# Loads of the attention sums one group ahead, one subtraction in another stage, two copies on ScalarE

## The edit

SyncE asks for the loads of group k+1, not k, in a slot. `attend` on VectorE loses the subtraction from the rows in `big` (it is made in HYP's `front`, as an instruction of its own with a wait behind it) and two small copies, which ScalarE makes in a new function `weights`; GpSimd waits for both before it gathers into a buffer again. On VectorE the sum's scan comes ahead of the scales, on ScalarE `keep_sums` ahead of `biased`.

```diff
@@ SyncE, GAT
-                if 0 <= s - SUMS_AFTER < NG:
-                    load_for_sums(sp, group(s - SUMS_AFTER))
+                if 0 <= s + 1 - SUMS_AFTER < NG:
+                    load_for_sums(sp, group(s + 1 - SUMS_AFTER))
@@ GpSimd, gathers of GAT
                     pool.wait_ge(GAT["taken"], G.g - (UNROLL - 1))
+                    pool.wait_ge(GAT["weights"], G.g - (UNROLL - 1))
@@ ScalarE, GAT
+            def weights(G):
+                rows_in.wait(act, "GAT", G)
+                rs = cols4(big, G, GROUP * ROW).rearrange("p (t c) -> p t c", c=ROW)
+                rd = rows_r[G.place].rearrange("p (t c) -> p t c", c=ROW)
+                S_.copy(cols4(sc_s, G, 16).rearrange("p (t c) -> p t c", c=4), rs[:, :, D:ROW])
+                S_.copy(cols4(sc_d, G, 16).rearrange("p (t c) -> p t c", c=4), rd[:, :, D:ROW]).then_inc(GAT["weights"], 1)
...
                     G = group(s)
+                    weights(G)
                     deviations(G, GAT, W8)
...
+                if 0 <= k - 4 < NG:
+                    keep_sums(group(k - 4))
                 if 0 <= k - 1 < NG:
                     biased(group(k - 1))
-                if 0 <= k - 4 < NG:
-                    keep_sums(group(k - 4))
@@ VectorE, GAT: attend
-                need(order.off)
-                done(V.tensor_tensor(rs[:, :, 0:D], rs[:, :, 0:D], over(wts["K2"][:, :], GROUP), ALU.subtract))
-                done(V.tensor_tensor(t4(v8[G.slot])[:, GROUP:W8], rd[:, :, 0:D], over(wts["K1"][:, :], GROUP), ALU.subtract))
-                done(V.tensor_copy(cols4(sc_s, G, 16).rearrange("p (t c) -> p t c", c=4), rs[:, :, D:ROW]))
-                V.tensor_copy(cols4(sc_d, G, 16).rearrange("p (t c) -> p t c", c=4), rd[:, :, D:ROW]
-                              ).then_inc(GAT["taken"], 1)
+                V.tensor_tensor(t4(v8[G.slot])[:, GROUP:W8], rd[:, :, 0:D], over(wts["K1"][:, :], GROUP), ALU.subtract
+                                ).then_inc(GAT["taken"], 1)
+                dve.wait_ge(GAT["taken"], G.g + 1)
                 need(order.off)
                 statistics(G, GAT, lambda t: v8[G.slot][:, t * P:(t + 1) * P], W8)
-                scales(G, GAT, W8)
@@ VectorE, GAT: order in a slot
                     attend(group(s))
+                if 0 <= k - 1 < NG:
+                    chain_products(group(k - 1))
+                if s < NG:
+                    scales(group(s), GAT, W8)
                 steps = steps_at(s)
...
-                if 0 <= k - 1 < NG:
-                    chain_products(group(k - 1))
                 if 0 <= k - 2 < NG:
                     leaky(group(k - 2))
...
+            dve.wait_ge(GAT["weights"], NG)
@@ VectorE, HYP: front
                 r = cols4(big, G, GROUP * ROW).rearrange("p (t c) -> p t c", c=ROW)[:, :, 0:D]
+                link(V.tensor_tensor(r, r, over(wts["K2"][:, :], GROUP), ALU.subtract))
                 V.tensor_tensor(r, r, t4(in_r[G.place]), ALU.add).then_inc(HYP["taken"], 1)
```

More of the change, by code:

```diff
@@ L361, in build_gnn @@
         GCN = loop_sems("gcn", "var dev norm h diag turned chained delta kept")
-        GAT = loop_sems("gat", "var dev taken norm h hT hTs al hh kept logits")
+        GAT = loop_sems("gat", "var dev taken weights norm h hT hTs al hh kept logits")
         MAPS = loop_sems("maps", "step ranked counted signed")
```

## The program it belongs to

```python
h = relu(layernorm(x));  x = x + L1(h)        # attention
h = relu(layernorm(x));  x = x + L2(h)        # hyperedges
# L1, per edge (src, dst), four heads:
alpha = leaky(a_src[src] + a_dst[dst], 0.2)
coeff = softmax of alpha over the edges that share dst
out   = segment_sum(h[src] * coeff, dst) + bias_g
out   = leaky(out, 0.01) @ W2.T + b2
```

## Baseline

| what | value |
|---|---|
| median of three runs | 3442.6 us |
| profiled execution: its own time, its span | 3443.02 us, 3441.2 us |
| busy: PE, DVE, ACT, POOL | 50%, 56%, 32%, 67% of the span |
| gathers of GAT (L803, GpSimd) | 392, from 976 to 1700 us; mean 962 and 951 ns; then idle 236.7 us, waiting for L2079 on DVE |
| slots 20 to 48 of GAT (both halves) | about 1207 to 1767 us |
| slots 49 to 69 of GAT (sums alone) | about 1767 to 1910 us |
| HYP | about 1938 to 2181 us: POOL busy 172.2, DVE 168.4, ACT 136.0 us |

### One profiled run, no edit

The page is one execution under the profiler, slowest core; times in us unless marked ns, Lnnn a source line. Parts: engine busy times, 40 slices in busy tenths (PEclk is TensorE's granted clock), DMA queues, the critical chain, the costliest instruction groups (busy, mean ns, idle before and its releaser), DMA issues.

```text
span 3441.2 us, 37840 instructions
## 1 busy us (share of the span) xinstructions
PE 1724.7 (50%) x7833; PEld 1286.0 (37%) x7833; DVE 1917.5 (56%) x6452; ACT 1098.5 (32%) x2977; POOL 2314.4 (67%) x1989
## 2 busy tenths in 40 slices
PE   1441008887425533343345333667777646555553
PEld 1441006777302212111123233445555535445543
DVE  7974448878524634434436577533333338666664
ACT  1321006765325533333332455322222222221220
POOL 4776877888877753343200577688888878888887
PEclk9655558989757866666665555666666658666676
DMA  8999993556522332222224355556555546555554
GB/s 186 259 314 361 338 338 78 62 62 113 67 53 79 83 81 76 66 82 76 59 70 130 100 131 130 115 110 117 114 113 112 117 110 139 113 116 110 117 112 75
DMA packets 429398, 437.26 MB, mean 127 GB/s; under 512 B 63107, under 2 KB 354798, under 8 KB 428976
## 3 DMA queue, kind: packets, MB, share of 16 engines
q0 software_dynamic: 128576, 130.98, 23.8%
q1 hardware_dynamic: 237472, 240.03, 22.8%
q10 hardware_dynamic: 63251, 65.24, 6.7%
HBM read 248.75 MB, written 187.31 MB: 127 GB/s over the span
## 4 chain that ended last, share of the span: by engine, by line
POOL 51%; issue 18%; DVE 10%; DMA 8%; ACT 7%; PE 5%; ACTq 1%; SPq 1%; DVEq 0%; POOLq 0%
POOL out_dram L744 25%; POOL work L730 11%; POOL big L730 6%; DMA work<-gat_h 4%; ACT work L1360 4%; POOL big L776 3%; POOL work L776 3%; POOL big L803 2%; POOL work L803 2%; DVE work L1937 2%; PE bank L1069 1%; PE bank L953 1%; DVE work L2225 1%; DMA out_dram<-big,idx_add_s 1%; ACT work L1422 1%
## 5 line engine op out<-in xcount | busy, mean ns | idle before, releaser
L1951 DVE TENSOR_TENSOR_SCAN work<-work,bank 128x512 f32<-128x512 bf16 (+1 forms) x294 | 364.1, 1264 | 314.2 <-PE bank L953 288.2
L803 POOL DMA_INDIRECT big<-out_dram,idx_src_d x196 | 188.6, 962 | 292.1 <-DVE sc_d L2079 236.7
L730 POOL DMA_INDIRECT work<-d,idx_run_d x196 | 187.3, 955 | 273.5 <-DVEq L335 214.1
L744 POOL DMA_INDIRECT out_dram<-work,idx_add_s x196 | 313.1, 1597 | 63.5 <-issue 59.4
L744 POOL DMA_INDIRECT out_dram<-big,idx_add_d x196 | 314.8, 1606 | 59.7 <-issue 59.1
L744 POOL DMA_INDIRECT out_dram<-big,idx_add_s x196 | 307.6, 1569 | 61.4 <-issue 56.1
L1353 ACT ACTIVATE work<-work,eps_col 128x4 f32<-128x4 f32 (+1 forms) x196 | 58.6, 299 | 662.0 <-DVE work L1927 661.2
L730 POOL DMA_INDIRECT big<-x_by_edge,idx_e_s x196 | 217.5, 1110 | 74.1 <-issue 59.4
L953 PE MATMUL bank<-ident,work 128*128 128x128 f32 x392 | 105.3, 421 | 292.6 <-ACT work L1360 170.5
L1360 ACT ACTIVATE work<-work 128x128 f32<-128x128 f32 x588 | 236.7, 480 | 47.8 <-DVE work L1946 47.8
L730 POOL DMA_INDIRECT work<-he,idx_last_s x196 | 191.9, 979 | 75.5 <-issue 59.4
(11 more groups left out here) (406 smaller groups left out, 5316.0 us busy)
## 6 DMA issues: line engine op xcount, KB each, us to landing
out_dram<-work SPq DMA_DIRECT2D x57, 726.0 KB, 9.0
work<-in_x_dram SPq DMA_DIRECT2D x57, 704.0 KB, 10.2
edge_w<-work SPq DMA_DIRECT2D x49, 512.0 KB, 2.8
work<-edge_w ACTq DMA_DIRECT2D x49, 512.0 KB, 3.6
work<-flags_src SPq DMA_DIRECT2D x98, 128.0 KB
gat_h<-work SPq DMA_DIRECT2D x49, 256.0 KB
work<-gat_h SPq DMA_DIRECT2D x49, 256.0 KB
work<-flags_dst SPq DMA_DIRECT2D x98, 128.0 KB
```

What stands on the lines that cost most here:

```text
L730: g_.indirect_dma_start(to, None, table_ap, bass.IndirectOffsetOnAxis(ap=f[:, at_:at_ + 1], axis=0)).then_inc(of_rows(name).of(G), 16)
L744: g_.indirect_dma_start(table[:, :], bass.IndirectOffsetOnAxis(ap=of[:, at_:at_ + 1], axis=0), row, None, compute_op=ALU.add).then_inc(add ...
L803: g_.indirect_dma_start(to[:, t * ROW:(t + 1) * ROW], None, table, bass.IndirectOffsetOnAxis(ap=of[:, at_:at_ + 1], axis=0)).then_inc(rows ...
L1951: return V.tensor_tensor_scan(to, flag_b[G.place][rows, :], of, before if G.from_(1) else 0.0, ALU.mult, ALU.add)
```

## Expected

The prediction took GAT's slots 20 to 48 to be bound by a loop through all engines, not by any one. 3443 us less 222 in those slots plus 3 in HYP gave about 3223 us, range 3180 to 3290.

## Timing with the edit

The kernel now needs 8.7% less time.

The kernel after takes 3145.52 us (median of four runs, 3141.41 to 3147.84) against 3442.93 us before: a ratio of 0.9134, 95% interval 0.9118 to 0.9150, or 297 us less. The forecast was 3223 us with a range of 3180 to 3290; the direction is right, the size is not.

A forecast was written before the change was run, and what follows sets the result against it.

The forecast's parts named there:

- this loop: GAT slots 20 to 48: a loop through all engines, VectorE idle 11.2 of 19.0 us; the stage's waits 263.4 us.
- a whole slot to land in: GAT slots 20 to 48: a load asked for one group ahead has a slot to land in, cutting the loop.
- plain slots: GAT slots 20 to 48: about 10 us each, with GpSimd's 8 gathers of 0.94 + 0.30 us; 18 before.
- the sum over the stage: GAT slots 20 to 48: 29 slots of 560 us, 21 plain at 10 and 8 softmax at 16, take 338: about 222 less.
- the softmax slot: GAT slots 20 to 48: 8 softmax slots, 23 us each before, were to take 16 us each.
- The second step that failed: GAT's sums alone, slots 49 to 69: stay nearly as they are, since stores do not hold up their loads.
- the subtraction would cost HYP about 3 us: HYP, 49 groups: about 0.75 us more VectorE each, against 0.88 us idle before its scan; 3 us charged, at most 37.
- The way to end slower: GAT's loop closes again through the stores, slots keep 19 us, HYP pays the whole subtraction: 3480 us; chance of slower 0.02.

## Afterwards

### Why the prediction was right about the cause and wrong about the size

The main cause is the early request of the loads. Before, the loads for the sums stood behind the stores of the same slot in SyncE's queue, so that ScalarE's work, the store's wait, the load, the spread and the product followed each other in every slot, and VectorE waited 11.2 of 19.0 us. With the loads alone asked for one group ahead and nothing else changed, the kernel took 3172.5 us, 273 us less than the one before; with all else changed and the loads left where they were, 3401.8 us, 44 us less. The forecast named this loop and where to cut it, and that held. Its picture of the cut did not hold in one point: it gave the load a whole slot to land in, but the load is still asked for only 5.3 us before its product (5.0 us before). The gain is that VectorE works on the next group in that time. The loop was loosened rather than removed: the product waits 35.7 us over the 20 plain slots instead of 219.3.

That plain slots (those without softmax steps) would come to about 10 us, paced by eight gathers, held nearly: they take 9.4 us. GpSimd's wait for buffers fell from 236.7 to 1.2 us, and its gathers ran without a break, 10.3 us a group. With seven gathers a group instead of eight, slots 20 to 48 took 286 us instead of 296, and not the 261 or so that the gathers alone would have given by estimate (28 groups at 1.24 us less): the loop through stores and loads paced the plain slots then, at 8.9 us.

The step that failed is the sum over the stage: 29 slots of 560 us, of which 21 plain ones at 10 and 8 softmax ones at 16 would take 338, for 222 us less. The traces show 28 slots of 565 us that now take 296: 269 less, or 47 us more than the sum. The largest term that was mis-sized is the softmax slot, put at 16 us without a working: eight of them took 108.6 us, 13.6 each, which is 19 us. The plain slots at 9.4 instead of 10 are 13 us, one plain slot too many in the sum 10 us, and the 560 for 565 the other 5. Plain slots can be shorter than the 10.3 us of their gathers because GpSimd gathers up to four groups ahead: the longer softmax slots let it run ahead, and the plain slots after them, 8 to 10 us, use up that lead. The average slot is 10.6 us. Why a softmax slot needs only 13.6 us is shown in part: the early loads alone brought it from 23.9 to 15.0, and the kernel after with VectorE's old order took 14.7. What the higher granted clock of TensorE gave there was not tried.

A lower bound on the stage, taken from the engine that runs without a break, would have come closer: 392 gathers from 976 us on at 0.94 + 0.30 us end at about 1463. They ended at 1483, as the mean gather became 0.99 us (0.96 before).

The second step that failed is that the end of the stage, where only sums are left, would stay nearly as it is, because its loads are not held up by stores. It was put at nothing and fell from 147 to 117 us. Two thirds of that are its first slots: SyncE stores group s-2 up to slot 50, so the old loop still held there. From VectorE's start on group 48 to the product of slot 52 it was 54 us before and 33 after, 32 with the loads alone and 52 with all but the loads: the loads again. The last 12 groups, 41.7 us before and 34.4 after, owe theirs to ScalarE's new order: with that order alone undone they were 3.48 us apart again as before (2.86 with it), and took 7.4 us more in all; the kernel took 11 us more. There the projection had to wait for a copy that stood behind another wait, a loop that the trace of the kernel before shows and that has nothing to do with loads. The order of VectorE's scan counts in the softmax slots: with it alone undone they took 14.7 us instead of 13.6, or 8.6 us for the eight, and the kernel 14 us more.

That the subtraction would cost HYP about 3 us held nearly. From its first to its last gather HYP takes 245.7 us before, 245.8 with the loads alone, and 249.3 to 250.6 in the kernel after and its four variants, which all have the subtraction moved: 4 to 5 us, since it fell into VectorE's 0.88 us of waiting and the four gathers go on setting the pace.

The way to end slower, the loop closed again through the stores with slots of 19 us, did not come about in the kernel after: its plain slots take 9.4 us.

### What to carry to other kernels

Where loads and stores share one queue that works in order, a load stands behind whatever the store before it waits for; ask for it one step earlier before making any engine faster: here that was worth 273 us, and all the lighter and reordered work without it 44. When a loop is cut, find the engine whose work then runs without a break and take the end of that work as a lower bound beside the sum over the slots; then ask how far below it the loosened loop lies, which here showed only with a gather left out. And a copy that is ready should not be queued behind an instruction that waits: changing two calls around on ScalarE brought the last 12 groups from 3.48 to 2.86 us each. On the first point the Trainium skill, Perfetto Trace Analysis, section DMA Optimizations, says that it may make sense, above all where there are loops, to give inputs to one DMA-capable engine and outputs to another; no run here tried that.

### What the runs showed of the hardware

A gather of 128 rows holds GpSimd for 0.94 us (median) and is followed by 0.30 us of issue, in all kernels here. An unbroken row of such gathers shows a busy share of only some three quarters (223.5 of 296 us), while the DMA engines are busy 0.51 of the time. The Trainium skill, Perfetto Trace Analysis, section What "DMA-bound" means, counts it as a bound of its own when the issuing engine's track is solid DMA slices, a window that is the making of descriptors and not the moving of data. This trace agrees with the solid track, if the 0.30 us of issue are counted with the slices; that the 0.94 us go into descriptors no run here shows. With seven gathers instead of eight the kernel took 37 us less.

TensorE's granted clock in slots 20 to 48 rose from 0.66 to 0.80 when the same matmuls (651 and 648 in the records) were done in about half the time. The spread takes 0.60 us at the lower level (1.2 GHz; the one at 1267.75 us before, granted 0.50) and 0.39 us at the higher (2.4 GHz; the one at 1259.32 us after, granted 1.00). TensorE was busy 191 us in this stretch, not 212. What that was worth in time was not tried by itself; it may be part of why a softmax slot takes 13.6 us.
